# Decoder layer on one core: attention with early exponential tables, an earlier first normalisation and the second norm's transposes in one slot

### What does this kernel compute?

```python
# x: (8, 224, 512), ctx: (8, 750, 256), 16 heads of 32
x = x + mamba(layernorm(x))
qh = (layernorm(x) @ Wq + bq)                     # the first norm of the stage
scores = qh @ kh.T / sqrt(32)                     # kh = ctx @ Wk + bk
x = x + (softmax(scores) @ vh) @ Wo + bo          # vh = ctx @ Wv + bv
rh = gelu(layernorm(x) @ rW1 + rb1)               # the second norm; the router
probs = softmax(rh @ rW2 + rb2)                   # top 2 of 4 experts, then the experts
```

### What does the change do?

After every root and every GELU, ScalarE takes one exponential of one element. The first norm's first normalisation goes ahead of the row maximum of slot 6. The attention outputs of slot 5 go to the end of slot 4. The second norm's two transposes go from slots 9 and 10 into slot 10 (one in its middle, one at its end), and the first two hidden products both go to the end of slot 11.

```diff
 # vector
+                if among(a, B) and sl == 6:
+                    normalise(a, 0, 0)
                 if among(s, STEPS):
                     negative_max(s, 0)
-                if combine and sl != 9:
+                if combine and sl not in (5, 9):
                     outputs(J)
...
-                    if sl == 6:
-                        normalise(a, 0, 0)
...
-                    if sl in (11, 13, 14, 15):
-                        hidden(c, {11: 0, 13: 3, 14: 5, 15: 7}[sl])
+                    if sl in (12, 13, 14, 15):
+                        hidden(c, {12: 1, 13: 3, 14: 5, 15: 7}[sl])
...
                     if sl != 8:
                         inverse_sums(J, 1)
+                    if sl == 4:
+                        outputs(J)
...
                     if 11 <= sl < 15:
-                        hidden(c, {11: 1, 12: 2, 13: 4, 14: 6}[sl])
+                        hidden(c, {11: 0, 12: 2, 13: 4, 14: 6}[sl])
 # scalar
             def deviation(b, w):
                 act.wait_ge(var[w], b + 1)
                 nc.scalar.activation(rstd[:, w], rstd[:, w], ACT.Sqrt).then_inc(std[w], 1)
+                exponential_table()
+
+            def exponential_table():
+                table_asked[0] += 1
+                if table_asked[0] > 1:
+                    act.wait_ge(table_ready, table_asked[0] - 1)
+                nc.scalar.activation(table_row[:], ident[0:1, 0:1], ACT.Exp).then_inc(table_ready, 1)
...
                 nc.scalar.activation(rh[:], rh[:], ACT.Gelu).then_inc(rh_done, 1)
+                exponential_table()
...
                 if sl == 10 and among(c, B):
+                    turned_norm(c, 1, 0)
+                if sl == 11 and among(c, B):
                     turned_norm(c, 1, 1)
...
-                if sl == 9 and among(c, B):
-                    turned_norm(c, 1, 0)
 # tensor
                     if sl == 10:
-                        turn_norm(c, 1, 1)
-                    if 11 <= sl < 15:
-                        hidden(c, {11: 1, 12: 2, 13: 4, 14: 6}[sl])
+                        turn_norm(c, 1, 0)
+                    if 12 <= sl < 15:
+                        hidden(c, {12: 2, 13: 4, 14: 6}[sl])
                 if among(s, STEPS):
                     scores(s, 1)
...
-                    if sl == 9:
-                        turn_norm(c, 1, 0)
-                    if sl in (10, 12, 13, 14):
-                        hidden(c, {10: 0, 12: 3, 13: 5, 14: 7}[sl])
+                    if sl == 10:
+                        turn_norm(c, 1, 1)
+                    if sl == 11:
+                        hidden(c, 0)
+                        hidden(c, 1)
+                    if sl in (12, 13, 14):
+                        hidden(c, {12: 3, 13: 5, 14: 7}[sl])
```

More of the change, by code:

```diff
@@ L1150, in attention @@
         st, mv, rstd = sb("st", [TT, 4, 6]), sb("mv", [TT, 4, 2]), sb("rstd", [TT, 2, 2])
+        table_row = sb("table_row", [1, 1])
         ps = ctx.enter_context(nc.psum_tensor("t_ps", [P, 8, 512], F32))
@@ L1160, in attention @@
             sem(n) for n in ("route", "shifted", "exped", "masked", "ranked", "rank_read", "indexed", "tile_full"))
-        consts_set, rows_set, q_scaled = (sem(n) for n in ("consts_set", "rows_set", "q_scaled"))
+        consts_set, rows_set, q_scaled, table_ready = (sem(n) for n in ("consts_set", "rows_set", "q_scaled", "table_ready"))
         score_mm, max_done, turn_mm, turn_done = (sem(n) for n in ("score_mm", "max_done", "turn_mm", "turn_done"))
@@ L1592, in _ @@
         def _(act):
+            table_asked = [0]
             def exponentials(g):
```

### What does the profiler show before the change?

How to read it: one execution, slowest core, us unless ns; L and a number is a source line. 1 busy time by engine, 2 the same in 40 slices (tenths; PEclk the granted TensorE clock), 3 DMA queues, 4 the chain that set the end, 5 groups by cost and what they waited for, 6 DMA issues and landing times. The chain is left out here.

```text
span 2540.2 us, 39842 instructions
## 1 busy us (share of the span) xinstructions
PE 2405.3 (95%) x14548; PEld 2011.0 (79%) x14548; DVE 1474.3 (58%) x2060; ACT 1231.9 (48%) x2663; POOL 1345.6 (53%) x960
## 2 busy tenths in 40 slices
PE   6999899999999999978999999898999999999997
PEld 5867589999999996546667766765889998999996
DVE  7804599999999995446666766663532232212312
ACT  4335387778777763324544454432532332323332
POOL 2413378878887784255566566652180070007586
PEclk9999999999999999989999999989999999999999
DMA  4326776667765665365465545631540040002323
GB/s 114 121 82 208 242 224 205 182 184 215 207 191 176 207 201 144 115 154 133 103 143 135 136 120 126 141 109 38 197 144 35 33 158 21 33 17 99 105 75 111
DMA packets 233850, 341.96 MB, mean 135 GB/s; under 512 B 35199, under 2 KB 161799, under 8 KB 232661
## 3 DMA queue, kind: packets, MB, share of 16 engines
q1 hardware_dynamic: 214981, 286.22, 39.8%
q0 software_dynamic: 14624, 50.40, 6.3%
q10 hardware_dynamic: 4080, 3.18, 0.5%
HBM read 212.08 MB, written 127.65 MB: 134 GB/s over the span
## 5 line engine op out<-in xcount | busy, mean ns | idle before, releaser
L982 DVE TENSOR_TENSOR_SCAN s_h<-s_decay,s_ub 128x928 f32<-128x928 f32 x256 | 527.3, 2080 | 7.7 <-PE s_ub L1011 1.1
L1022 PE MATMUL s_yps<-s_hc,identity 128*128 128x224 f32 x2016 | 424.2, 353 | 1.4 <-POOL s_hc L846 1.0
L2251 DVE TENSOR_TENSOR e_hl<-e_ps,e_hh 128x256 fp32r<-128x256 f32 x256 | 108.0, 424 | 485.6 <-ACT e_ps L2328 485.6
L901 ACT ACTIVATE s_decay<-s_dt,s_A 128x224 f32<-128x224 f32 x1024 | 388.0, 472 | 0.0
L1368 DVE TENSOR_REDUCE t_nmax<-t_ps 112x1 fp32r<-112x752 f32 x256 | 240.3, 939 | 233.6 <-PE t_ps L1694 233.2
L1022 PEld LDWEIGHTS s_yps<-s_hc,identity 128*128 128x128 f32 x2016 | 362.5, 190 | 3.4 <-POOL s_hc L846 3.0
L2327 ACT ACTIVATE e_hh<-e_ps,e_b 128x256 fp32r<-128x256 f32 x256 | 121.9, 476 | 483.4 <-PE e_ps L2364 483.0
L1325 POOL TENSOR_TENSOR t_part<-t_pT 125x672 f32<-125x672 f32 x128 | 206.9, 1617 | 263.1 <-ACT t_pT L1599 260.8
L1599 ACT ACTIVATE t_pT<-t_ps 125x448 f32<-125x448 f32 x384 | 180.9, 545 | 254.3 <-PE t_ps L1720 254.1
L846 POOL TENSOR_TENSOR s_hc<-s_h,carry 128x896 f32<-128x896 f32 x128 | 248.2, 1950 | 72.9 <-DVE s_h L982 48.4
L846 POOL TENSOR_TENSOR s_hc<-s_h,s_Cc 128x896 f32<-128x896 f32 x128 | 248.1, 1948 | 68.4 <-DVE s_h L982 49.8
(11 more groups left out here) (265 smaller groups left out, 5103.9 us busy)
## 6 DMA issues: line engine op xcount, KB each, us to landing
s_ut<-ut_d SPq DMA_DIRECT2D x192, 128.0 KB, 3.3
carry<-in_L_ffn_We POOLq DMA_DIRECT2D x24, 1024.0 KB, 5.8
t_k<-kh_d SPq DMA_DIRECT2D x64, 375.0 KB, 6.3
xs_d<-s_zero SPq DMA_DIRECT2D x30, 512.0 KB, 4.0
ut_d<-a_x SPq DMA_DIRECT2D x31, 448.0 KB, 5.6
kh_d<-s_kh SPq DMA_DIRECT2D x32, 375.0 KB, 2.7
kl_d<-s_kl SPq DMA_DIRECT2D x32, 375.0 KB, 3.2
v_d<-s_v SPq DMA_DIRECT2D x48, 250.0 KB
```

The costliest lines, as they stand in the source:

```text
L901: ins = nc.scalar.activation(decay[:, u % 2, :, n, 2:SLOT], dts[:, u % 2].rearrange("p (s t) -> p s t", s=NSEG), ACT.Exp, scale=A[:, u % C ...
L982: nc.vector.tensor_tensor_scan(h[:, k].rearrange("p n t -> p (n t)"), decay[:, u % 2, k].rearrange("p n t -> p (n t)"), ub[:, s % 2, AT:AT ...
L1022: ins = nc.tensor.matmul(yps[:, u % 2, 0:L], ident[:], hc[:, u % 2, :, n], start=(n == 0), stop=(n == NS - 1))
```

### How fast was the old version?

| what | value |
|---|---|
| median of three runs | 2543.09 us (2539.82 to 2544.78) |
| profiled execution, span | 2540.2 us |
| attention's steady stretch, 1027 to 1760 us | 733.0 us |
| in it, TensorE busy | 667.84 us |
| in it, VectorE / ScalarE / GpSimd busy | 453.67 / 317.24 / 417.17 us |
| in it, mean granted TensorE clock | 0.95 |

### What was predicted before the run?

The prediction took TensorE to bound the attention stage (busy 667.84 of 733.0 us). Its terms summed as -6 - 5 + 8 + 8 = +5 us, giving 2548 us, range 2528 to 2562 us.

### What happened to the run time?

Run time went up by 1.3%.

The changed kernel took 2580.49 us (2575.86 to 2580.72, four runs) against 2543.43 us before (also four runs, 2539.82 to 2544.78): it is slower by 37 us, outside the predicted range. The ratio of the comparison is 1.0129, with a 95% interval from 1.0102 to 1.0156; the quotient of the two medians, 1.0146, lies inside it, so the loss is some 33 to 37 us. The profiled execution took 2575.86 us, with a span of 2574.3 us, 34.1 us more than the span before.

What follows compares the result with a forecast made beforehand.

Steps and rivals of the forecast that it cites:

- TensorE bounds the stage, and the change can only win or lose its idle time: Attention stage: TensorE is busy 667.84 of 733.0 us, so only its idle time, waiting for VectorE or ScalarE, can change.
- Little of the transposes' 13.2 us of waits stays won, 5 us: Slots 9 and 10: waits for normalised rows mostly return as waits for low queries and row maximum; 5 us won.
- Slots 10 and 11 lose the hidden products that covered the row maximum, 8 us: Slots 10 and 11: a maximum of 0.93 us uncovered, about 1 us more waiting in eight iterations, +8 us.
- The table load ahead of the turned maximum costs 8 us: Behind the GELU: a 1.28 us load ahead of the turned maximum's copy holds TensorE as long, six iterations, about +8 us.
- The output projection's wait goes, -6 us: Output projection: its wait for the attention outputs, 5.8 us in total, mostly goes as they come a slot earlier; -6 us.
- Behind the roots the early load gains nothing: After the roots: the early table load fills idle time, and TensorE gains nothing directly.

### Why was the prediction wrong?

The forecast was 2548 us, slower by 5; measured were 2580.49 us, slower by 37. The direction was right, the size was not.

**The main cause.** Moving the second norm's transposes into slot 10 and the first two hidden products to the end of slot 11 made slots 9 to 11 (each measured from its first row maximum to that of the next slot) longer by 26.7 us over eight iterations, of the 34.1 us by which the profiled span grew. That move alone, made in the kernel before, gave 2571.76 us (ratio 1.0107, 1.0076 to 1.0139); taken back from the changed kernel it left 2552.55 us (1.0043, 1.0017 to 1.0068). It acts in two ways. TensorE idles a little more there, 8.6 us over all iterations. And behind the lengthened idling its clock falls to 1.2 GHz for longer: in these slots 64.9 us at half clock instead of 23.9. Half clock costs at most half of its time (six products took 1.44 us that took 0.81 us at full clock), so the 41.0 us more cost up to 20.5 us. TensorE's busy time in these slots grew by 18.1 us, which with the 8.6 us makes the 26.7. Filling the waits with products that nobody reads kept the clock at 1.00 in the six iterations filled throughout and shortened the span from 2574.3 to 2558.4 us, 11.2 us of it in these slots.

The Trainium skill, "TensorE: Matmul & The Clock Gate", in its table of terms ahead of Part 1, puts the penalty of throttled time at that time times one less the granted fraction, half of it at half clock. By that rule the 41.0 us cost 20.5 us, an estimate; the traces agree within what they can tell, with 18.1 us more of busy time.

**The steps.**

- *TensorE bounds the stage, and the change can only win or lose its idle time.* This step failed: matmuls also got slower. TensorE was busy 19.0 us longer with the same 14548 matmuls, 18.1 of them in slots 9 to 11. The trace before showed that it could happen: in iteration 4 slots 9 to 11 took 17.5 us at a mean clock of 0.90, in iteration 3 15.9 us at 1.00, with the same work. Some iterations lost clock there before the change.
- *Little of the transposes' 13.2 us of waits stays won, 5 us.* The first half held: the wait fell to 1.2 us and came back on the low queries (8.0 us; VectorE's rounding remainder of the queries) and on the row maximum (23.6 to 38.8 us over the whole kernel). The 5 us did not, as more came back than had gone: TensorE's waits from the start of slot 9 up to the scores of slot 10's second half were 17.3 us before and 21.2 after, summed over the iterations. So 3.9 us were lost where 5 were to be won.
- *Slots 10 and 11 lose the hidden products that covered the row maximum, 8 us.* The mechanism was right: the waits from there to the end of slot 11 grew from 1.3 to 6.0 us, 4.7 us against 8 forecast. What was missing is what the idling does to the clock. The term that was mis-sized is that of slots 9 to 11 in all: 5 us won and 8 lost made 3 us, and 26.7 were measured, 8.6 of it idle time and 18.1 busy time at the lower clock, which the forecast had put at nothing.
- *The table load ahead of the turned maximum costs 8 us.* Right for slot 1: it grew by 1.5 us in five iterations and 1.9 in the last, 9.5 in sum, and without the GELU's exponential it was as long as before. That kernel took 2563.48 us, 17 us less than the changed one, so by the medians the exponential costs more than the wait that was forecast.
- *The output projection's wait goes, -6 us.* Half right: it fell from 5.8 to 1.1 us and slot 5 won 4.1 us, but slot 4, which now holds the outputs, lost 2.4. Slots 4 to 7 won 2.7 us together; in the traces of three further kernels with the same code in these slots it was 1.2 to 5.7 us.
- *Behind the roots the early load gains nothing.* This held as far as it was seen: with the transposes put back and both kinds of early exponential in place, slots 9 to 11 were within 0.7 us of before. The roots' exponentials were not taken out by themselves.

What stays open: whether the transposes or the hidden products make the loss, which were moved together; in which slots the kernel without the GELU's exponential gained more than slot 1's 9.5 us, its shorter runs having the higher clock; and how the remaining loss of the filled kernel divides between uncovered waits and filling.

### What carries over to other kernels?

Work on the bounding engine that stands between a short product and the reduction it waits for is cover, even if it waits itself; before gathering it into one slot, count what each of the emptied slots has left to cover with. Where TensorE has several short waits in a row, read the granted clock behind them, iteration by iteration: if the same slots already run at half clock in some iterations, a microsecond more of idling can cost several (here 8.6 us more of idling went with 26.7 us more of time). A table load put early fills idle time only if, on the engine that loads, nothing that the bounding engine awaits stands right behind it; here such a copy came later, and slot 1 took 1.5 us longer in each of five iterations.

### What did the runs show of the hardware?

The clock fell with no long wait: of the three waits around the fall shortly before 1450.1 us in the changed kernel the longest was 1.54 us, and TensorE was busy 4.27 of the 6.60 us up to there. In iteration 3 of the kernel before, with 2.40 us of waits in slots 9 to 11, it stayed at full clock; in iteration 4, with the same 2.40 us, it did not.

An engine with more to do finished sooner: with identity products put into TensorE's waits (130 instructions for 117 in iteration 3) slots 9 to 11 took 18.9 us instead of 21.6.

The same kernel's executions differ with the clock: of 14 runs of the kernel before, the shortest took 2532.33 us at a mean granted clock of 0.981, the longest 2553.95 us at 0.974.
